# Moving the gate's bias to TensorE, the softmax denominators to ScalarE, and the statistics to a later slot, in a fused attention and mixture-of-experts kernel

## The chip, the cores and the metric

One Trainium2 chip, one core. The metric is device microseconds of one execution, as the median of several. The core has TensorE (PE, with its weight loads shown as PEld), VectorE (DVE), ScalarE (ACT), GpSimd (POOL) and SyncE (SP), which issues most DMAs.

## The reference

Two residual blocks on x (32 batches of 256 rows of 128):

```python
x = x + gnn(layernorm(x), adj)      # 8 heads of depth 16
#   scores = q @ k.T / 4 + log(adj + 1e-6); attn = softmax(scores)
#   out = (attn @ v) @ Wo.T + bo
x = x + ffn(layernorm(x))           # 8 experts of width 512, 2 per row
#   gate = x @ Wg.T + bg; the two best experts; p = softmax of their two scores
#   out = sum over the two of p[e] * (relu(x @ W1[e].T + b1[e]) @ W2[e].T + b2[e])
```

## The kernel before, in words

There are two stages. In the first, each iteration `b` of the loop `batches` handles one batch of attention and pieces of its neighbours. Every engine has its own `body(b, ...)`, whose order is the order of its queue; engines meet only at semaphores. PE, ACT and DVE go through eight groups `m` = 0..7 (two heads by half of the queries). For each, PE makes scores in psS (`scores`, two groups ahead), DVE takes their negated maximum (`nmax`), ACT exponentiates (`ex`), PE transposes (psT), DVE multiplies by the adjacency (`pT`), and PE multiplies by the values (`values`, psO, once per two groups, one pair late).

Between these stand the small steps of other batches:

- front: layernorm of a later batch. DVE takes `bn_stats` and `bn_aggr` of xin, POOL makes `rstd` and `shift` with a chain of four dependent instructions on 128x2 (add, power, two products), ACT normalises (`xn`), PE projects q and k into psQ, ACT copies, POOL splits them into bf16 pieces (`parts`, three instructions), SP stores the pieces to DRAM and loads them back spread by head into `qp` and `kp` (one store, six loads). PE needs them for `scores` of group 0 of the next batch, issued at m = 6.
- tail: output projection of batch b-1 in psR, residual `x1`, `bn_stats`/`bn_aggr` for the second layernorm, and a second four-instruction chain on POOL (`rstd2`, `shift2`), for ACT's `rows` at m = 1.
- last: gate scores of batch b-2 in psX, bias added by DVE (`gate`), `max`, `max_index`, `onehot`, ranks by PE in psR, `posn` and `base` on DVE (two additions), the denominator `den2`, `possel`, `posi`.
- end: POOL scatters the rows of batch b-3 to their experts with four indirect DMAs.

The second stage runs 136 tiles of expert work (`tiles`), which starts when everything is routed.

The `ge_apart` helper is a wait on its own instruction slot; `Chain` counts instructions of one engine so that a dependent one can wait for its predecessor.

Of the kernel before, what the change touches and what calls it, by code (L numbers as in the profile page):

```python
# [18 lines left out]
P = 128  # L19
# [10 lines left out]
SLOTS = 2  # L30
# [84 lines left out]
def adj_moe_kernel(nc, x, adj_t, Wq, Wk, Wv, Wo, bo, Wg, bg, W1t, b1t, W2t, b2, out):  # L115
# [29 lines left out]
    with ExitStack() as ctx:  # L145
# [18 lines left out]
        neg_half = sb("neg_half", [P, 2])  # L164
        minus1 = sb("minus1", [P, 2])
# [20 lines left out]
        mv = sb("mv", [P, 2, NC, 2])  # L186
        rstd = sb("rstd", [P, 2, NC])
        shift = sb("shift", [P, 2, NC])
        var_e = sb("var_e", [P, NC])
# [16 lines left out]
        mv2 = sb("mv2", [P, NC, 2])  # L206
        var2 = sb("var2", [P, NC])
        rstd2 = sb("rstd2", [P, NC])
        shift2 = sb("shift2", [P, NC])
        rows = sb("rows", [P, 2, NC, SLOTS, ROW])  # L210
        x2T = sb("x2T", [P, N])
        gate = sb("gate", [P, NC, E])
# [5 lines left out]
        base = sb("base", [P, E])  # L218
        posn = sb("posn", [P, NC, E])
# [83 lines left out]
        s_rstd2 = sem("s_rstd2")  # L303
# [4 lines left out]
        s_gate = sem("s_gate")  # L308
        s_top = sem("s_top")
        s_gexp = sem("s_gexp")  # L310
# [66 lines left out]
        def batches(eng, body, chains=()):  # L377
            pipeline(eng, body, -4, 4, (NB - 8) // 2, 2, NB + 3, chains)
# [49 lines left out]
        def _(sp):  # L428
# [7 lines left out]
            def body(b, i, par):  # L436
                if has(b, 4, NB):

                    _, q = use(i, par, 4)
                    ge_apart(sp, s_xn, b + 3)  # L440
                    ge(sp, s_xb, b + 3)
                    sp.dma_start(chunks(xin[:, q, :]), batch_of(x_v, b + 4)).then_inc(s_xin[q], DMA)
                if isinstance(b, int) and b == -4:
                    small_weights()
# [6 lines left out]
                if has(b, 2, NB):  # L451
# [4 lines left out]
                    sp.dma_start(parts_dram[q].rearrange("s p t -> p s t"), parts[:, q, :, :]).then_inc(s_store[q], DMA)  # L456

                    ge_apart(sp, s_store[q], DMA * (h + 1))
# [56 lines left out]
        def _(pool):  # L515
# [8 lines left out]
            link.count(g.memset(minus1[:, :], -1.0))  # L524
            link(g.memset(adj_eps[:, :], ADJ_EPS))
            pool.sem_inc(s_const, 1)

            def later_constants():
# [9 lines left out]
                for tile, step, n in ((base, CAP, E), (ebase, CAP, E), (iota_t, 1, NTILES)):  # L538
                    link.count(g.iota(tile[:, :], pattern=[[step, n]], base=0, channel_multiplier=0,
                                      allow_small_or_imprecise_dtypes=True))  # L540
# [22 lines left out]
            def body(b, i, par):  # L563
# [12 lines left out]
                if has(b, 3, NB):  # L576

                    h, q = use(i, par, 3)
                    ge_apart(pool, s_ln, b + 4)
                    link(g.tensor_scalar(var_e[:, :], mv[:, q, :, 1], LN_EPS, None, ALU.add))  # L580
                    link(g.tensor_tensor(rstd[:, q, :], var_e[:, :], neg_half[:, :], ALU.pow))  # L581
                    link(g.tensor_tensor(shift[:, q, :], mv[:, q, :, 0], rstd[:, q, :], ALU.mult))
                    g.tensor_tensor(shift[:, q, :], shift[:, q, :], minus1[:, :], ALU.mult).then_inc(s_rstd, 1)
                    if isinstance(b, int) and b == -3:
                        pool.wait_ge(s_w, DMA * 7)
                    pool.wait_ge(s_xin[q], DMA * (h + 1))
                    g.tensor_tensor(chunks(x1[:, tile_span((b + 3) * NC, NC)]), chunks(xin[:, q, :]),
                                    bo_bc[:, :].unsqueeze(1).broadcast_to([P, NC, D]), ALU.add).then_inc(s_xb, 1)
# [10 lines left out]
                if has(b, -1, NB):  # L599

                    ge_apart(pool, s_ln2, b)
                    ge_apart(pool, s_x2, b - 1)
                    link(g.tensor_scalar(var2[:, :], mv2[:, :, 1], LN_EPS, None, ALU.add))
                    link(g.tensor_tensor(rstd2[:, :], var2[:, :], neg_half[:, :], ALU.pow))
                    link(g.tensor_tensor(shift2[:, :], mv2[:, :, 0], rstd2[:, :], ALU.mult))
                    g.tensor_tensor(shift2[:, :], shift2[:, :], minus1[:, :], ALU.mult).then_inc(s_rstd2, 1)

            batches(pool, body, [(link, 2 * 9)])
# [23 lines left out]
        def _(act):  # L632
# [14 lines left out]
            def body(b, i, par):  # L647
                for m in range(GR):
# [9 lines left out]
                    if m == 1 and has(b, -2, NB):  # L658
                        h, q = use(i, par, -2)
                        ge(act, s_sc[q], DMA * NC * SLOTS * h)  # L660
                        ge_apart(act, s_rstd2, b - 1)
                        for c in range(NC):
                            ins = s.activation(rows[:, q, c, 0, 0:D], x1[:, tile_span((b - 2) * NC + c, 1)],
                                               ACT.Identity, bias=shift2[:, c:c + 1], scale=rstd2[:, c:c + 1])
# [19 lines left out]
                    if m == 5 and has(b, 3, NB):  # L684
# [3 lines left out]
                        for c in range(NC):  # L688
                            ins = s.activation(xn[:, q, c * D:(c + 1) * D], xin[:, q, c * D:(c + 1) * D], ACT.Identity,
                                               bias=shift[:, q, c:c + 1], scale=rstd[:, q, c:c + 1])  # L690
                        ins.then_inc(s_xn, 1)
                    if m == 6 and has(b, -2, NB):
# [4 lines left out]
                        ins.then_inc(s_gexp, 1)  # L697
# [46 lines left out]
        def _(dve):  # L744
# [16 lines left out]

            def body(b, i, par):


                for m in range(GR):
                    end, last, tail, front = has(b, -3, NB), has(b, -2, NB), has(b, -1, NB), has(b, 3, NB)
                    _, qe = use(i, par, -3)
                    _, q2 = use(i, par, -2)
                    h3, q3 = use(i, par, 3)
# [15 lines left out]
                    if m == 4 and last:  # L785
                        ge_apart(dve, s_gin, b - 1)
                        for c in range(NC):
                            link.count(v.max(top[:, c, :], gate[:, c, :]))
# [35 lines left out]
                    if m == 1 and front:  # L824
                        ge_apart(dve, s_ln, b + 3)
                        ge_apart(dve, s_xin[q3], DMA * (h3 + 1))
                        for c in range(NC):
                            link.count(v.bn_stats(stats[:, c, :], xin[:, q3, c * D:(c + 1) * D]))
# [9 lines left out]
                    if m == 3 and front:  # L838
                        link.after_apart()
                        for c in range(NC):  # L840
                            ins = v.bn_aggr(mv[:, q3, c, :], stats[:, c, :])
# [3 lines left out]
                    if m == 4 and last:  # L845
                        link.after_apart()
                        for c in range(NC):
                            link.count(v.max_index(topi[:, c, :], top[:, c, :], gate[:, c, :]))
# [338 lines left out]
```

## Time and profile before

| | us |
|---|---|
| median of 3 runs | 770.95 (770.29 to 771.91) |
| the profiled execution | 771.12 |
| its span | 769.4 |
| first stage, about | 0 to 481 |
| hand-over and routing tables, about | 481 to 493 |
| expert tiles, about | 493 to 769 |

Busy over the span: PE 87%, DVE 77%, POOL 74%, ACT 72%. The granted TensorE clock is full except at the start and between 460 and 500 us. A timeline row gives its start from the span's start, its duration, and in brackets the idle time of the engine before it with what ended it. Durations of neighbouring DVE rows overlap by some 0.08 us, so what an instruction costs its engine is the distance from its start to the next start.

### The profile page before, as it was taken

What the parts mean: (1) busy time and instruction counts of PE and PEld (TensorE: products, weight loads), DVE (VectorE), ACT (ScalarE), POOL (GpSimd) and SP (SyncE); (2) the same over time, 40 slices, a digit from 0 to 9 for tenths busy, and PEclk for the clock granted to TensorE, in tenths of its full rate; (3) what the DMA queues carried; (4) which work ended last, traced back from release to release, by engine and by line L of the source; (5) the groups of instructions that cost most, each with busy time, mean ns of one, the idle gap of its engine ahead of it and who ended that gap; (6) DMA issues with size and microseconds to landing.
All of it is one profiled execution on the core that took longest, in us unless ns stands there. A gap on an engine that the chain in (4) does not pass through costs nothing.

```text
span 769.4 us, 28560 instructions
## 1 busy us (share of the span) xinstructions
PE 672.9 (87%) x7061; PEld 584.9 (76%) x7062; DVE 594.9 (77%) x1925; ACT 554.5 (72%) x1507; POOL 570.6 (74%) x710
## 2 busy tenths in 40 slices
PE   3589889898898998989888894499999999999995
PEld 1467777677776776767777773399999999999994
DVE  1479999999999999999999995366666666666663
ACT  3468878788787888878888773277777777777772
POOL 5655877878788787887878746277878788887786
PEclk9999999999999999999999996599999999999998
DMA  1866746455464554646546561245555555555453
GB/s 55 204 172 171 209 127 169 121 151 153 123 175 121 151 148 131 174 117 153 142 130 170 150 159 50 70 61 68 72 66 69 68 69 69 69 69 67 64 69 39
DMA packets 105676, 88.76 MB, mean 115 GB/s; under 512 B 12440, under 2 KB 90912, under 8 KB 105632
## 3 DMA queue, kind: packets, MB, share of 16 engines
q1 hardware_dynamic: 80960, 68.95, 34.8%
q0 software_dynamic: 24096, 19.03, 19.0%
q8 instruction: 19, 0.31, 0.2%
q10 hardware_dynamic: 576, 0.27, 0.1%
q14 instruction: 25, 0.20, 0.1%
HBM read 51.87 MB, written 36.32 MB: 115 GB/s over the span
## 4 chain that ended last, share of the span: by engine, by line
PE 39%; POOL 16%; issue 16%; DMA 12%; DVE 11%; SPq 3%; DVEq 1%; ACT 1%; POOLq 1%; ACTq 0%
PE psS L1129 8%; PE psT L1129 7%; PE psQ L1141 7%; PE psR L1141 7%; POOL routed_rows L574 6%; DMA kp<-qk_parts 5%; DMA qk_parts<-parts 3%; DVE pT L812 3%; SPq L466 2%; PE psO L1005 2%; PE psS L981 2%; POOL parts L597 2%; POOL rest L595 2%; DMA out<-yw,xr 2%; POOL rstd L581 1%
## 5 line engine op out<-in xcount | busy, mean ns | idle before, releaser
L643 ACT ACTIVATE ex<-psS,nmax 128x256 f32<-128x256 f32 x512 | 216.0, 478 | 65.6 <-DVE nmax L774 58.5
L623 POOL DMA_INDIRECT out<-yw,xr x136 | 211.6, 1556 | 66.6 <-issue 29.1
L774 DVE TENSOR_REDUCE nmax<-psS 128x2 f32<-128x512 f32 x256 | 172.8, 675 | 36.3 <-PE psS L981 35.0
L574 POOL DMA_INDIRECT routed_rows<-rows,posi x128 | 127.2, 993 | 67.8 <-DVE posi L822 35.9
L812 DVE SCALAR_TENSOR_TENSOR pT<-adj_in,psT 128x512 f32<-128x512 f32 x256 | 170.7, 667 | 0.5 <-PE psT L990 0.4
L990 PE MATMUL psT<-ident,ex 128*128 128x128 f32 x1024 | 156.0, 274 | 0.0
L943 DVE TENSOR_SCALAR hT<-psT,b1T 128x128 f32<-128x128 f32 x272 | 83.0, 346 | 86.0 <-PE psT L1129 85.8
L990 PEld LDWEIGHTS psT<-ident,ex 128*128 128x128 f32 x1024 | 121.7, 142 | 3.9 <-issue 0.2
L981 PE MATMUL psS<-kp,qp 96*128 96x256 bf16 x512 | 100.0, 277 | 23.7 <-DMA kp<-qk_parts 22.5
L1005 PE MATMUL psO<-pT,vaug 128*32 128x128 f32 x2048 | 83.1, 280 | 25.9 <-DVE pT L812 25.8
L725 ACT ACTIVATE hT<-psS,b1T 128x128 f32<-128x128 f32 x272 | 83.8, 359 | 9.7 <-issue 6.7
L1129 PE MATMUL psS<-xrT,w1s 128*128 128x128 f32 x544 | 86.3, 282 | 0.5
L1005 PEld LDWEIGHTS psO<-pT,vaug 128*32 128x32 f32 x2048 | 48.5, 109 | 50.3 <-DVE pT L812 34.5
L735 ACT ACTIVATE w1s<-w1T 128x512 f32 x136 | 85.6, 630 | 0.0
L1129 PE MATMUL psT<-xrT,w1s 128*128 128x128 f32 x544 | 83.6, 277 | 0.0
L1129 PEld LDWEIGHTS psS<-xrT,w1s 128*128 128x128 f32 x544 | 72.2, 193 | 3.6 <-ACT hT L725 1.3
L981 PEld LDWEIGHTS psS<-kp,qp 96*128 96x128 bf16 x512 | 43.0, 99 | 39.7 <-DMA kp<-qk_parts 15.5
L1129 PEld LDWEIGHTS psT<-xrT,w1s 128*128 128x128 f32 x544 | 72.4, 194 | 0.0
L1141 PE MATMUL psR<-w2T,hT 128*128 x544 | 71.9, 275 | 0.4 <-issue 0.4
L1141 PE MATMUL psQ<-w2T,hT 128*128 x544 | 71.9, 275 | 0.0
L1141 PEld LDWEIGHTS psR<-w2T,hT 128*128 128x128 f32 x544 | 66.2, 192 | 0.6 <-issue 0.6
L1141 PEld LDWEIGHTS psQ<-w2T,hT 128*128 128x128 f32 x544 | 66.2, 192 | 0.0
(149 smaller groups left out, 1105.5 us busy)
## 6 DMA issues: line engine op xcount, KB each, us to landing
qk_parts<-parts SPq DMA_DIRECT2D x32, 384.0 KB, 2.7
xr<-routed_rows SPq DMA_DIRECT2D x136, 65.0 KB, 2.0
adj_in<-in_adj_t SPq DMA_DIRECT2D x32, 256.0 KB, 3.4
qp<-qk_parts SPq DMA_DIRECT2D x32, 192.0 KB
kp<-qk_parts SPq DMA_DIRECT2D x32, 192.0 KB
xin<-in_x SPq DMA_DIRECT2D x32, 128.0 KB, 3.4
qp<-qk_parts SPq DMA_DIRECT2D x32, 128.0 KB
kp<-qk_parts SPq DMA_DIRECT2D x32, 128.0 KB
```

The costliest lines, as they stand in the source:

```text
L574: g.indirect_dma_start(xs, bass.IndirectOffsetOnAxis(ap=posi[:, q, k:k + 1], axis=0), rows[:, q, c, s, :], None).then_inc(s_sc[q], DMA)
L623: g.indirect_dma_start(out, bass.IndirectOffsetOnAxis(ap=xr[:, v, D:D + 1].bitcast(U32), axis=0), yw[:, v, :], None, compute_op=ALU.add).t ...
L643: ins = s.activation(ex[:, m % 2, j * N:(j + 1) * N], psS[:, m % 2, j * N:(j + 1) * N], ACT.Exp, bias=nmax[:, m % 4, j:j + 1])
L725: ins = s.activation(hT[:, w, c * P:(c + 1) * P], psS[:, w, c * P:(c + 1) * P], ACT.Relu, bias=b1T[:, ds(e * FC + c, 1)])
L735: s.activation(w1s[:, w, :], w1T[:, ds(e * F, F)], ACT.Copy).then_inc(f_w1, 1)
L774: v.tensor_reduce(nmax[:, (m + 2) % 4, :], psS[:, m % 2, :].rearrange("p (j k) -> p j k", j=2), AX.X, ALU.max, negate=True).then_inc(s_max, 1)
L812: v.scalar_tensor_tensor(out=pT[:, m % 4, :].rearrange("p (j k) -> p j k", j=2), in0=adj_in[:, par, qc * N:(qc + 1) * N].unsqueeze(1) .bro ...
L981: ins = t_.matmul(psS[:, m % 2, j * N:(j + 1) * N], qp[:, q, h0 + j, qc * P:(qc + 1) * P], kp[:, q, h0 + j, :], start=True, stop=True)
L990: ins = t_.transpose(psT[:, m % 2, k * P:(k + 1) * P], ex[:, m % 2, k * P:(k + 1) * P], ident[:, :])
L1005: ins = t_.matmul(psO[r:r + VW, col:col + P], vaug[:, q, c, h0 + j, :], pT[:, (2 * g + j // 2) % 4, at:at + P], start=(c == 0), stop=(c == ...
L1129: ins = t_.matmul(h, w1s[:, w, c * P:(c + 1) * P], xrT[:, w, :], start=True, stop=True)
L1141: ins = t_.matmul(ps[:, 0:D], hT[:, w, c * P:(c + 1) * P], w2T[:, ds(e * (FC * D) + c * D, D)], start=(c == 0), stop=(c == FC - 1))
```

## The change

1. **Gate bias.** `gate_bias` (once, on DVE in iteration 0) splits bg into three bf16 pieces, in rows 0, 32 and 64 of `bg_rows`. PE adds them to psX with one more bf16 matmul per chunk; DVE's `gate` addition goes, and `max` and `max_index` read psX.
2. **Denominator.** `den2` = egap + 1 moves from DVE to ACT, behind egap.
3. **Ranks and base.** PE writes ranks and counts into psQ instead of psR, no longer waiting for the residual; one DVE addition on 128x24 replaces `posn` (128x16) and `base` (128x8).
4. **One chain.** The two POOL chains become one on 128x4 at the end of the iteration. The order on POOL becomes scatter, parts, x1, chain.
5. **Statistics later.** DVE's front `bn_stats` moves from m = 1 to m = 5 and `bn_aggr` from m = 3 to behind `pT` of m = 7, one batch further ahead; the loops start at b = -5.
6. **Rows sooner.** SP loads xin of batch b+5 between the store of the parts and the six loads.

```diff
-            pipeline(eng, body, -4, 4, (NB - 8) // 2, 2, NB + 3, chains)
+            pipeline(eng, body, -5, 4, (NB - 10) // 2, 2, NB + 3, chains)
...
@@ SP, behind the store of the parts and ahead of the six loads @@
+                if has(b, 5, NB):
+                    ge_apart(sp, s_xn, b + 4)
+                    ge(sp, s_xb, b + 4)
+                    sp.dma_start(chunks(xin[:, q, :]), batch_of(x_v, b + 5)).then_inc(s_xin[q], DMA)
...
@@ POOL, last in the body @@
+                if has(b, 4, NB) or has(b, -1, NB):
+                    lo, hi = 0 if has(b, 4, NB) else NC, 2 * NC if has(b, -1, NB) else NC
...
+                        ge_apart(pool, s_ln, b + 5)
+                        ge_apart(pool, s_xn, b + 4)
...
+                        ge_apart(pool, s_ln2, b)
+                        ge_apart(pool, s_x2, b - 1)
+                    link(g.tensor_scalar(rstd[:, lo:hi], mv[:, lo:hi, 1], LN_EPS, None, ALU.add))
+                    link(g.tensor_tensor(rstd[:, lo:hi], rstd[:, lo:hi], neg_half[:, lo:hi], ALU.pow))
+                    link(g.tensor_tensor(shift[:, lo:hi], mv[:, lo:hi, 0], rstd[:, lo:hi], ALU.mult))
+                    g.tensor_tensor(shift[:, lo:hi], shift[:, lo:hi], minus1[:, lo:hi], ALU.mult).then_inc(s_rstd, 1)
...
@@ ACT, m == 1 and m == 6 @@
-                        ge_apart(act, s_rstd2, b - 1)
+                        ge_apart(act, s_rstd, b + 4)
...
-                        ins.then_inc(s_gexp, 1)
+                        ins.then_inc(s_gap, 1)
+                        ge_apart(act, s_gap, b - 1)
+                        s.activation(den2[:, :], egap[:, :], ACT.Identity, bias=one[:, 0:1]).then_inc(s_gexp, 1)
...
@@ DVE, m == 7, ahead of pT @@
-                        link.after()
-                        v.tensor_tensor(base[:, :], psR[:, NC * E:(NC + 1) * E], base[:, :], ALU.add).then_inc(s_rin, 1)
-                        dve.wait_ge(s_gexp, b - 1)
-                        link.count(v.tensor_scalar(den2[:, :], egap[:, :], 1.0, None, ALU.add))
+                        ge_apart(dve, s_rank, b - 1)
+                        ge(dve, s_rin, b - 2)
+                        v.tensor_tensor(posn[:, q2, :, :],
+                                        psQ[:, 0:(NC + 1) * E].rearrange("p (c e) -> p c e", c=NC + 1),
+                                        posn[:, 1 - q2, NC, :].unsqueeze(1).broadcast_to([P, NC + 1, E]),
+                                        ALU.add).then_inc(s_rin, 1)
...
-                    if m == 3 and last:
-                        dve.wait_ge(s_gate, b - 1)
-                        v.tensor_tensor(gate[:, :, :], psX[:, 0:NC * E].rearrange("p (c e) -> p c e", c=NC),
-                                        bg_bc[:, :].unsqueeze(1).broadcast_to([P, NC, E]), ALU.add).then_inc(s_gin, 1)
...
@@ PE, m == 3 and m == 6 @@
+                            t_.matmul(psX[:, c * E:(c + 1) * E], x2T[:, c * P:(c + 1) * P], wgT[:, :],
+                                      start=True, stop=False)
+                            ins = t_.matmul(psX[:, c * E:(c + 1) * E], ones_bf[:, :], bg_rows[:, :],
+                                            start=False, stop=True)
...
-                        if has(b, -1, NB):
-                            pe.wait_ge(s_res, b)
+                        ge(pe, s_qk, b + 3 if has(b, 2, NB) else NB)
```

The order shows at three places of one iteration. On DVE, from `pT` of m = 6 to `possel` at the end of the batch, before:

```order
L812 SCALAR_TENSOR_TENSOR pT<-adj_in,psT 128x512
L858 BN_AGGR mv<-stats 128x2 x2
L865 TENSOR_TENSOR posn<-psR,base 128x16
L774 TENSOR_REDUCE nmax<-psS 128x2
L800 TENSOR_TENSOR base<-psR,base 128x8
L802 TENSOR_SCALAR den<-egap 128x2
L812 SCALAR_TENSOR_TENSOR pT<-adj_in,psT 128x512
L870 TENSOR_TENSOR possel<-onehot,posn 128x32
```

and with the change:

```order
L827 SCALAR_TENSOR_TENSOR pT<-adj_in,psT 128x512
L875 BN_AGGR mv<-stats 128x2 x2
L788 TENSOR_REDUCE nmax<-psS 128x2
L814 TENSOR_TENSOR posn<-psQ,posn 128x24
L827 SCALAR_TENSOR_TENSOR pT<-adj_in,psT 128x512
L853 BN_AGGR mv<-stats 128x2 x2
L881 TENSOR_TENSOR possel<-onehot,posn 128x32
L885 RECIPROCAL rows<-den 128x2
```

The additions `posn` and `base` are one, `den` is gone, and the front `bn_aggr` (L853) now stands behind `pT` of m = 7 (L827). Also on DVE, from `nmax` of group 5 on (m = 3), before:

```order
L774 TENSOR_REDUCE nmax<-psS 128x2
L812 SCALAR_TENSOR_TENSOR pT<-adj_in,psT 128x512
L831 TENSOR_TENSOR gate<-psX,bg_bc 128x16
L841 BN_AGGR mv<-stats 128x2 x2
L774 TENSOR_REDUCE nmax<-psS 128x2
L788 MAX top<-gate 128x8 x2
```

Neither the gate's addition nor the front `bn_aggr` stands there with the change, and the front `bn_stats` stands at m = 5, from `max_index` to `onehot`, so:

```order
L827 SCALAR_TENSOR_TENSOR pT<-adj_in,psT 128x512
L860 MAX_INDEX topi<-top,psX 128x8 x2
L788 TENSOR_REDUCE nmax<-psS 128x2
L827 SCALAR_TENSOR_TENSOR pT<-adj_in,psT 128x512
L843 BN_STATS stats<-xin 128x6 x2
L867 TENSOR_TENSOR onehot<-psX,topi 128x32
```

On POOL an iteration before is this, up to the parts, with the second chain (L603 to L606) behind them:

```order
L569 TENSOR_SCALAR rows<-rows 128x4
L574 DMA routed_rows<-rows,posi 67584x130 x4
L580 TENSOR_SCALAR var_e<-mv 128x2
L581 TENSOR_TENSOR rstd<-var_e,neg_half 128x2
L582 TENSOR_TENSOR shift<-mv,rstd 128x2
L583 TENSOR_TENSOR shift<-shift,minus 128x2
L587 TENSOR_TENSOR x<-xin,bo_bc 128x256
L595 TENSOR_TENSOR rest<-qk,parts 128x512
L596 TENSOR_TENSOR parts<-qk,parts 128x2x256
L597 TENSOR_TENSOR parts<-rest,parts 128x512
L603 TENSOR_SCALAR var<-mv 128x2
```

and with the change, complete:

```order
L569 TENSOR_SCALAR rows<-rows 128x4
L574 DMA routed_rows<-rows,posi 67584x130 x4
L582 TENSOR_TENSOR rest<-qk,parts 128x512
L583 TENSOR_TENSOR parts<-qk,parts 128x2x256
L584 TENSOR_TENSOR parts<-rest,parts 128x512
L592 TENSOR_TENSOR x<-xin,bo_bc 128x256
L603 TENSOR_SCALAR rstd<-mv 128x4
L604 TENSOR_TENSOR rstd<-rstd,neg_half 128x4
L605 TENSOR_TENSOR shift<-mv,rstd 128x4
L606 TENSOR_TENSOR shift<-shift,minus 128x4
L362 UNCONDITIONAL_BRANCH
```

The parts (L582 to L584) now stand straight behind the scatter, and one chain on 128x4 stands last.

## Rows read from the trace of the kernel before

**Rows 1.** Busy time by engine in three windows; instruction counts in brackets.

```profile
core 0: us, PE busy (x) PEld busy (x) DVE busy (x) ACT busy (x) POOL busy (x), PEclk, DMA share, GB/s
85.98:414.81 328.83, 293.89 (x3555) 237.12 (x3554) 314.96 (x1009) 267.83 (x722) 263.60 (x408) 1.00 0.56 146
401.14:414.81 13.67, 12.24 (x151) 9.88 (x150) 13.17 (x43) 11.14 (x32) 10.96 (x17) 1.00 0.57 146
520.00:770.00 250.00, 239.32 (x2101) 235.44 (x2099) 153.09 (x498) 173.91 (x491) 195.91 (x126) 0.99 0.52 66
```

**Rows 2.** Two DVE lines over the kernel: ns min/median/max, first and last start.

```profile
L802 DVE TENSOR_SCALAR den<-egap x32: 155/502/674, 70.0 to 479.8; 128x2 f32<-128x2 f32 x32
...
L870 DVE TENSOR_TENSOR possel<-onehot,posn x32: 176/178/192, 70.6 to 480.1; 128x32 f32<-128x32 bf16 x32
```

**Rows 3.** Timeline of DVE, one batch and its neighbours (start us, us, instruction).

```profile
207.31 0.67 DVE L812 SCALAR_TENSOR_TENSOR pT<-adj_in,psT 128x512 f32<-128x512 f32 x1
...
210.62 0.47 DVE L828 BATCH_NORM_STATS2 stats<-xin 128x6 f32<-128x128 f32 x2
...
211.02 0.67 DVE L774 TENSOR_REDUCE nmax<-psS 128x2 f32<-128x512 f32 x1
...
213.07 0.69 DVE L774 TENSOR_REDUCE nmax<-psS 128x2 f32<-128x512 f32 x1 [0.35 <-PE psS L981]
...
214.27 0.17 DVE L831 TENSOR_TENSOR gate<-psX,bg_bc 128x16 f32<-128x16 f32 x1
...
214.36 0.24 DVE L841 BATCH_NORM_AGGREGATE mv<-stats 128x2 f32<-128x6 f32 x2
...
214.51 0.66 DVE L774 TENSOR_REDUCE nmax<-psS 128x2 f32<-128x512 f32 x1
...
220.51 0.15 DVE L800 TENSOR_TENSOR base<-psR,base 128x8 f32<-128x8 f32 x1
...
220.58 0.49 DVE L802 TENSOR_SCALAR den<-egap 128x2 f32<-128x2 f32 x1
...
220.99 0.67 DVE L812 SCALAR_TENSOR_TENSOR pT<-adj_in,psT 128x512 f32<-128x512 f32 x1
...
226.76 0.69 DVE L774 TENSOR_REDUCE nmax<-psS 128x2 f32<-128x512 f32 x1 [0.35 <-PE psS L981]
```

**Rows 4.** Timeline of POOL in the same batch.

```profile
210.32 1.08 POOL L574 DMA_INDIRECT routed_rows<-rows,posi  x1 [1.17 <-DVE posi L822]
...
215.24 0.24 POOL L580 TENSOR_SCALAR var_e<-mv 128x2 f32<-128x2 f32 x1
...
215.56 0.72 POOL L581 TENSOR_TENSOR rstd<-var_e,neg_half 128x2 f32<-128x2 f32 x1
...
217.53 1.16 POOL L595 TENSOR_TENSOR rest<-qk,parts 128x512 f32<-128x512 f32 x1
...
219.89 1.16 POOL L597 TENSOR_TENSOR parts<-rest,parts 128x512 bf16<-128x512 f32 x1
```

**Rows 5.** Timeline of PE in the same batch.

```profile
208.04 0.64 PE L1005 MATMUL psO<-pT,vaug 128*32 128x128 f32 x16 [1.03 <-DVE pT L812]
...
212.65 0.38 PE L981 MATMUL psS<-kp,qp 96*128 96x256 bf16 x2
...
217.10 0.39 PE L981 MATMUL psS<-kp,qp 96*128 96x256 bf16 x2 [0.40 <-DMA kp<-qk_parts]
```

**Rows 6.** Timeline of ACT in the same batch.

```profile
206.77 0.84 ACT L643 ACTIVATE ex<-psS,nmax 128x256 f32<-128x256 f32 x2 [0.96 <-DVE nmax L774]
...
210.95 0.89 ACT L663 ACTIVATE rows<-x,shift,rstd 128x128 f32 x2
```

**Rows 7.** Timeline of SP's queue: the last load of the next batch's kp.

```profile
212.78 0.42 SPq L466 DMA_DIRECT2D kp<-qk_parts  x1
```

**Rows 8.** Timeline of DVE, batch 29.

```profile
433.08 0.69 DVE L774 TENSOR_REDUCE nmax<-psS 128x2 f32<-128x512 f32 x1 [0.69 <-PE psS L981]
...
440.38 0.68 DVE L812 SCALAR_TENSOR_TENSOR pT<-adj_in,psT 128x512 f32<-128x512 f32 x1
```

**Rows 9.** Timeline of PE while the pipeline fills.

```profile
40.68 0.61 PE L981 MATMUL psS<-kp,qp 96*128 96x256 bf16 x2 [2.63 <-DMA kp<-qk_parts]
```

More of the change, by code:

```diff
@@ L185, in adj_moe_kernel @@
         stats = sb("stats", [P, NC, 6])
[L186 to L189, printed above, removed]
+        mv = sb("mv", [P, 2 * NC, 2])
+        rstd = sb("rstd", [P, 2 * NC])
+        shift = sb("shift", [P, 2 * NC])
         xn = sb("xn", [P, 2, NC * D])
@@ L217, in adj_moe_kernel @@
         den2 = sb("den2", [P, NC])
-        base = sb("base", [P, E])
-        posn = sb("posn", [P, NC, E])
+        one = sb("one", [P, 1])
+        posn = sb("posn", [P, 2, NC + 1, E])
         possel = sb("possel", [P, NC, SLOTS, E])
@@ L436, in body @@
             def body(b, i, par):
[L437 to L444, printed above, removed]
                 if has(b, 1, NB):
@@ L524, in _ @@
             link.count(g.memset(minus1[:, :], -1.0))
+            link.count(g.memset(one[:, :], 1.0))
             link(g.memset(adj_eps[:, :], ADJ_EPS))
@@ L575, in body @@
                                                  rows[:, q, c, s, :], None).then_inc(s_sc[q], DMA)
[L576 to L588, printed above, removed]
                 if isinstance(b, int) and b == -1:
@@ L760, in small_weights, with gate_bias @@
                 dve.wait_ge(s_w, DMA * 7)
+            def gate_bias():
+                link.count(v.memset(bg_rows[:, :], 0.0))
+                link(v.tensor_copy(bg_part[:, 0, :], bg_bc[:, :]))
+                link(v.tensor_tensor(bg_rest[:, 0, :], bg_bc[:, :], bg_part[:, 0, :], ALU.subtract))
+                link(v.tensor_copy(bg_part[:, 1, :], bg_rest[:, 0, :]))
+                link(v.tensor_tensor(bg_rest[:, 1, :], bg_rest[:, 0, :], bg_part[:, 1, :], ALU.subtract))
+                link(v.tensor_copy(bg_part[:, 2, :], bg_rest[:, 1, :]))
+                for k in range(3):
+                    v.tensor_copy(bg_rows[32 * k:32 * k + 1, :], bg_part[32 * k:32 * k + 1, k, :]).then_inc(s_bg, 1)
             def body(b, i, par):
                 for m in range(GR):
-                    end, last, tail, front = has(b, -3, NB), has(b, -2, NB), has(b, -1, NB), has(b, 3, NB)
+                    end, last, tail, front = has(b, -3, NB), has(b, -2, NB), has(b, -1, NB), has(b, 4, NB)
                     _, qe = use(i, par, -3)
                     _, q2 = use(i, par, -2)
-                    h3, q3 = use(i, par, 3)
+                    h4, q4 = use(i, par, 4)
                     G = b * GR + m
@@ L785, in body @@
                     if m == 4 and last:
-                        ge_apart(dve, s_gin, b - 1)
+                        ge_apart(dve, s_gate, b - 1)
                         for c in range(NC):
-                            link.count(v.max(top[:, c, :], gate[:, c, :]))
+                            link.count(v.max(top[:, c, :], psX[:, c * E:(c + 1) * E]))
                     if m == 6 and tail:
@@ L847, in body @@
                         for c in range(NC):
-                            link.count(v.max_index(topi[:, c, :], top[:, c, :], gate[:, c, :]))
+                            ins = v.max_index(topi[:, c, :], top[:, c, :], psX[:, c * E:(c + 1) * E])
+                            if c < NC - 1:
+                                link.count(ins)
+                        ins.then_inc(s_gin, 1)
                     if m == 5 and last:
                         link.after()
+                        dve.wait_ge(s_gin, b - 1)
                         v.tensor_tensor(
@@ L881, in body @@
                         dve.wait_ge(s_late, 1)
+                        gate_bias()
             def middle():
                 for k, add in enumerate((P - 1, 0)):
-                    link.count(v.scalar_tensor_tensor(out=mid_i[:, k, :], in0=base[0:E, :], scalar=float(add),
+                    link.count(v.scalar_tensor_tensor(out=mid_i[:, k, :], in0=posn[0:E, (MID - 1) % 2, NC, :], scalar=float(add),
                                                       in1=ebase[0:E, :], op0=ALU.add, op1=ALU.subtract))
@@ L1081, in body @@
                                 for k in range(SLOTS):
-                                    t_.matmul(psR[:, c * E:(c + 1) * E], (before if c0 == c else ones_bf)[:, :],
+                                    t_.matmul(psQ[:, c * E:(c + 1) * E], (before if c0 == c else ones_bf)[:, :],
                                               onehot[:, c0, k, :], start=(c0 == k == 0),
```

90 lines of the change are left out of this document (47 added, 43 removed).

## The prediction

> **What bounds the kernel now.** I read the stages first. In 85.98:414.81 there are 24 equal iterations (408 POOL instructions, 17 in each), so one takes 328.83/24 = 13.70 us; DVE is busy for 13.17 of 13.67, PE for 12.24 [rows 1]. The expert tiles run PE at 239.3 of 250 us and nothing in them is touched [rows 1]. So the gain or loss is that of the first stage.
>
> Then I followed DVE through one iteration. `pT` of m = 7 ends at 207.31 + 0.67 = 207.98. PE starts `values` at 208.04 after 1.03 us of waiting for it, and from there on its queue has no idle time up to the scores of group 5 at 212.65 [rows 5]. DVE waits 0.35 us for these, at 213.07 [rows 3]. This stretch belongs to PE: 213.07 - 207.98 = 5.09 us, and 226.76 - 221.66 = 5.10 one iteration on [rows 3]. From 213.07 to the end of the next `pT` of m = 7 (220.99 + 0.67 = 221.66) DVE works almost without a pause: 8.59 us. The sum is the period, 13.69.
>
> In DVE's stretch one row is odd. `den`, an addition on 128x2, takes 0.49 us at 220.58, median 502 ns against a minimum of 155 [rows 2, 3]. It ends at 221.07; POOL's last parts instruction, 219.89 + 1.16, ends at 221.05 [rows 3, 4]. So DVE stands still until POOL is through. That ties the period to POOL: its scatter starts at 210.32 because `posi` comes then, and scatter, chain, `x1` and parts follow without a gap up to 221.05 [rows 4].
>
> The Trainium skill, page "SBUF — State Buffer", section "Who interferes with whom", says that `tensor_scalar` on SBUF operands can enter a mode that needs the port pair shared with GpSimd, and that the later of the two then blocks fully. The trace agrees for `den`: it ends within 0.02 us of POOL's instruction.
>
> **The change, part by part.** All costs are start to next start on DVE.
>
> *Removed from DVE's stretch.* `gate` 214.36 - 214.27 = 0.09; `bn_aggr` of the front 214.51 - 214.36 = 0.15 (it moves behind `pT` of m = 7, into PE's stretch); `base` 220.58 - 220.51 = 0.07; `den` 220.99 - 220.58 = 0.41. The wider `posn` adds about 0.01. `max` and `max_index` now read psX; `base` read PSUM in 0.15 us, so I add nothing, with 0.05 as the upper bound.
>
> *Added to it.* The front `bn_stats` at m = 5: 211.02 - 210.62 = 0.40 [rows 3]. It leaves PE's stretch, where DVE idled 0.35 anyway; that idle time becomes 0.35 + 0.40 - 0.15 = 0.60, and gives nothing back.
>
> So the stretch is 8.59 - 0.72 + 0.41 = 8.28 and the period 5.10 + 8.28 = 13.38 by this iteration. It holds a wait of PE, 0.40 us for kp [rows 5], which delays `nmax` of the next group by some tenths. Batch 29 shows the stretch without that wait, without the stall and without `bn_stats`: 440.38 + 0.68 - 433.08 = 7.98 [rows 8]. Less 0.16 for `gate` and `base` and 0.14 for `den` and a small gap at the absent `bn_aggr`, plus 0.40 and 0.01: 8.09, period 13.19. I take 13.27, a little nearer to the second since the next part removes the wait: 0.43 less than now, and 0.32 to 0.51 as bounds.
>
> *POOL's order.* The scatter ends at about 215.2, the parts start at 217.53 behind chain and `x1` [rows 4]. With the change they can start 2.3 us earlier, as soon as ACT's copies of psQ are there. The last kp load stands at 212.78, 5.4 us behind the end of the parts (221.05 - 13.68 = 207.37) [rows 4, 7]; it moves up by the 2.3 us, less about 0.4 for issuing the load of xin ahead of the six. SP is also held there by `s_xb` and `s_xn`: `x1` stands behind the parts on POOL, about 0.7 us, and the store has to land before the loads anyway, which took longer. So kp comes some 1.5 to 1.9 us sooner than now, and the 0.40 us of waiting is covered with over 1 us to spare. POOL has less to do: 17 instructions become 13, and it gets idle time instead of being full.
>
> *The chain.* It starts once the front `bn_aggr` is through, 0.15 us behind `pT` of m = 7, with 0.1 us for the semaphore. On 128x2, chain and `x1` together took 217.53 - 215.24 = 2.29 us, the power 0.72 of it [rows 4]. On 128x4 the power costs between 0.72 (all overhead) and 1.44 (all elements); `x1` is no longer in it. I take 2.1 us for the chain, at most 3.0. `rstd` is ready about 2.35 us behind `pT`; ACT starts `rows` at 210.95, 2.97 behind it [rows 6]. So it is hidden with 0.6 us to spare. The scatter may start up to half a microsecond later, which nothing waits for while POOL has idle time.
>
> *ACT.* `den2` costs one small activation, less than the 0.45 us of one of the two 128x128 `rows` [rows 6], and a wait on its input, some 0.5 us together as an estimate, in front of `ex` at m = 7, where ACT idles 0.96 us for `nmax` [rows 6]. Without that cover it would cost 0.5 us of each iteration.
>
> *PE.* Two bf16 matmuls on 8 columns behind the scores of group 5, where PE has more than a microsecond of slack, against a removed wait of the ranks for the residual: nothing.
>
> *Ends.* `gate_bias`, nine small DVE instructions at the 0.15 us of `base` [rows 3], with their waits about 1.5 us in iteration 0: behind it DVE would wait anyway, as PE waits 2.63 us for kp of the next batch [rows 9]. Nothing, at worst 1.5. Iterations 1 to 3, which have the same edits without the stall of `den` in part, some 0.9 together (an estimate, 0.3 each). From b = 28 on the front `bn_stats` and the stall are partly gone already: 0.5 for b = 28, 0.25 each for 29 to 31, and in the drain `gate`, `base` and `den` are latencies of their own on the path to the tables, about 0.5.
>
> **Sum.** 24 x 0.43 = 10.3, and 0.9 + 0.5 + 0.75 + 0.5 = 2.65 at the ends: 13.0 us less than the profiled execution, whose 771.12 us (span 769.4) is 0.17 over the median. That gives 758.1, and 757.9 against the median. With the bounds 0.32 and 0.51 per iteration the likeliest case reaches from 754.5 to 761.5, with a little for the ends.
>
> **Rivals.**
>
> *A smaller gain, 761.5 to 769.* The front `bn_stats` is 0.40 us put into the very stretch that ends last. If `den`'s stall was only waiting that DVE would have done one instruction later (for `nmax` or psT), the removed 0.41 is worth nothing and the period is 13.7 - 0.31 + 0.41 - 0.15 for kp, about 13.65: 24 x 0.05 + 2.6 gives 767. For it: in batch 29, without a stall, DVE still waits for PE, 0.69 us [rows 8]. Against: that wait is at group 5, and `pT` of m = 7 starts right behind `den`. In between lies another form: two-input instructions of DVE meeting POOL. The same section of the skill says that a DVE instruction with two SBUF inputs contends with a POOL instruction that reads SBUF. By rows: `possel` and `rows` = `rows` x egap will now stand beside the chain, and if the power held them they would lose up to 0.7 us per iteration, of which the 0.60 us of idle time before group 5 hides most: at most 0.1 to 0.3 us, 24 x 0.2 = 5, so 763. Against it: `possel` was never longer than 192 ns at a median of 178, although the chain stood beside it before too [rows 2]. Chance of a smaller gain 0.17.
>
> *A larger gain, under 754.* PE's stretch shrinks too, or `bn_stats` at m = 5 is hidden. DVE's own work would be 13.17 - 0.72 = 12.45 us, the floor; halfway there, 12.9, gives 24 x 0.8 + 2.6 = 22: 749. PE would then be busy for 12.3 of 12.9. Against: PE has no idle time in its stretch. Chance 0.11.
>
> *No measurable change, 769.4 to 772.5.* The stall of `den` moves to ACT or another wait of the same length. Chance 0.04.
>
> *Slower.* ACT's `rows` at m = 1 waits for the one chain, which now starts after `bn_aggr` of m = 7 instead of m = 6, with PE's scores of group 5 queued behind the transposes of `rows`. It decides if `rstd` comes more than about 1 us later than I estimate: 0.6 of slack on ACT and the 0.43 gained. If the power took four times as long, 2.9 us, `rows` would be 1.6 us late, the period 13.27 + 1.6 - 0.3, about 14.6: 24 x 0.9 - 2.6 makes 790. A chain of 3.0 us, my bound, would be 0.3 us late at most and stays faster. Against: four short rows on POOL, of which none grows that steeply between 128x2 and the 128x512 of the parts at 1.16 us [rows 4]. Chance 0.08 for this and for anything else on this side.
>
> **How the numbers follow.** Likeliest 0.60: 757.9. The range 752.5 to 766 takes in the likeliest, most of the smaller gain and part of the larger one, some 0.82. A change under 0.2% (1.5 us) can't be told from none. Faster 0.60 + 0.17 + 0.11 = 0.88, same 0.04, slower 0.08.
>
> **What would show it.** Right: iterations of 13.2 to 13.4 us; no DVE row near 0.5 us at m = 7; DVE's wait at group 5 about 0.6 us; no wait of PE for kp; POOL idle ahead of the chain; the parts straight behind the scatter; ACT's `rows` without a wait for `shift`. Wrong: a wait of `rows` on POOL, stretched `possel` rows, a power over 1.5 us, or a period set by some new wait in DVE's stretch, such as `max` on psX or `posn` on the ranks.

## The result: 1% slower

The changed kernel takes 778.72 us (778.43 to 779.76, four runs) against 770.62 before (769.95 to 771.91) on the same chip: a ratio of 1.0101, 95% interval 1.0087 to 1.0114. I had forecast 757.9 and 0.88 for faster. Its profiled execution has a span of 776.7, 7.3 us over that of before.

Two things went wrong, in different stages. The first table gives starts of rows, in us; hT is the tiles' first activation.

| | before | after |
|---|---|---|
| an iteration of the first stage | 13.70 | 13.71 |
| tables begin (`tab_e`) | 486.28 | 485.39 |
| first `hT` on DVE | 496.81 | 495.12 |
| first to last `hT` | 261.36 | 270.51 |

The first stage gained 1.7 us instead of 13, and the tiles, of which the change touches no line, lost 9.1.

**The first stage after.** Busy time by engine over 24 iterations and over the last of them, as [rows 1]:

```profile
87.28:416.30 329.02, 302.44 (x3603) 237.99 (x3602) 305.31 (x938) 279.68 (x745) 239.74 (x313) 1.00 0.60 146
402.59:416.30 13.71, 12.68 (x154) 10.02 (x152) 12.83 (x41) 11.68 (x32) 10.07 (x14) 1.00 0.55 138
```

DVE has 0.34 us less to do in 13.71 than before, POOL 0.9 less, and the period stands. DVE's timeline of one iteration, which answers to [rows 3]:

```profile
222.32 0.68 DVE L827 SCALAR_TENSOR_TENSOR pT<-adj_in,psT 128x512 f32<-128x512 f32 x1
222.91 0.24 DVE L853 BATCH_NORM_AGGREGATE mv<-stats 128x2 f32<-128x6 f32 x2
...
228.18 0.69 DVE L788 TENSOR_REDUCE nmax<-psS 128x2 f32<-128x512 f32 x1 [0.69 <-PE psS L994]
228.78 0.68 DVE L827 SCALAR_TENSOR_TENSOR pT<-adj_in,psT 128x512 f32<-128x512 f32 x1
229.58 0.69 DVE L788 TENSOR_REDUCE nmax<-psS 128x2 f32<-128x512 f32 x1
...
231.23 0.69 DVE L788 TENSOR_REDUCE nmax<-psS 128x2 f32<-128x512 f32 x1
231.84 0.68 DVE L827 SCALAR_TENSOR_TENSOR pT<-adj_in,psT 128x512 f32<-128x512 f32 x1
232.44 0.48 DVE L843 BATCH_NORM_STATS2 stats<-xin 128x6 f32<-128x128 f32 x2
232.95 0.19 DVE L867 TENSOR_TENSOR onehot<-psX,topi 128x32 bf16<-128x32 f32 x1
...
235.95 0.17 DVE L814 TENSOR_TENSOR posn<-psQ,posn 128x24 f32<-128x24 f32 x1
236.04 0.68 DVE L827 SCALAR_TENSOR_TENSOR pT<-adj_in,psT 128x512 f32<-128x512 f32 x1
```

and PE's scores of groups 6 and 7, of the same iteration:

```profile
229.16 0.38 PE L994 MATMUL psS<-kp,qp 96*128 96x256 bf16 x2
...
230.81 0.38 PE L994 MATMUL psS<-kp,qp 96*128 96x256 bf16 x2
```

The scores of group 6 end at 229.54 and its `nmax` starts at 229.58; those of group 7 end at 231.19 and its `nmax` starts at 231.23. The waits are too short to be printed. At group 6 DVE was free from about 229.37 (228.78 and the 0.59 that `pT` costs), so PE alone holds it there, just as at group 5. At group 7 DVE's own work, back to back from 229.58 on, is done at the same moment, so the two engines are level. Only `max`, `pT` and `max_index` stand between, which the change does not move, so I count up to group 7. PE's stretch thus reaches from `pT` of m = 7 (ends 223.00) to 231.23, 8.23 us, and DVE alone sets only the rest, 231.23 to 236.72, 5.49. One can tell such a place in a timeline by setting one engine's end beside the other's start and looking for a gap, not by the brackets.

POOL and ACT after, as [rows 4] and [rows 6]:

```profile
223.71 0.22 POOL L603 TENSOR_SCALAR rstd<-mv 128x4 f32<-128x4 f32 x1 [1.49 <-DVE mv L853]
224.01 1.04 POOL L604 TENSOR_TENSOR rstd<-rstd,neg_half 128x4 f32<-128x4 f32 x1
...
225.41 0.20 POOL L606 TENSOR_TENSOR shift<-shift,minus 128x4 f32<-128x4 f32 x1
```

```profile
226.10 0.87 ACT L663 ACTIVATE rows<-x,shift,rstd 128x128 f32 x2
```

`shift` is there at 225.61 and `rows` starts at 226.10 without a wait for it. No wait of PE for kp is left.

**The tiles after.** ACT at the first jump back of the tile loop, which unrolls 24 tiles a turn, after and then before:

```profile
556.23 0.63 ACT L738 ACTIVATE w1s<-w1T 128x512 f32 x1
559.99 0.62 ACT L728 ACTIVATE hT<-psS,b1T 128x128 f32<-128x128 f32 x2 [3.13 <-issue]
560.51 0.28 ACT L737 ACTIVATE xrT<-psX 128x128 f32<-128x128 f32 x1
560.67 0.64 ACT L738 ACTIVATE w1s<-w1T 128x512 f32 x1
```

```profile
557.71 0.63 ACT L735 ACTIVATE w1s<-w1T 128x512 f32 x1
558.84 0.63 ACT L725 ACTIVATE hT<-psS,b1T 128x128 f32<-128x128 f32 x2 [0.51 <-issue]
```

ACT stands still for 3.13 us with no semaphore to blame, and PE waits 1.69 us for its `hT`. The granted TensorE clock of 520:770 is 0.99 both before and after. A tile, `w1s` to `w1s`, takes 1.9 us; that at each of four jumps took 2.16, 2.13, 2.09 and 2.10 before and 4.44, 4.19, 4.36 and 3.93 after, 8.4 us more in all. The page's table of DMA queues has a second trace of it, in two rows of before and two of after:

```profile
q8 instruction: 19, 0.31, 0.2%
q14 instruction: 25, 0.20, 0.1%
```

```profile
q8 instruction: 22, 0.36, 0.2%
q14 instruction: 47, 0.39, 0.2%
```

Queue 14 carried 22 more packets of instructions, of 8 KB each. The cause that I set out to test is the place of ACT's code. The loops start at b = -5 and make 11 turns instead of 12, so more iterations are written out. ACT's tile loop, 333 instructions long, begins at instruction 684 of its stream instead of 586; these places are counted in the program, no view shows them.

### The profile page after: what moved, and what is told of

Its sections match the earlier page's. It is cut to its first block, busy times and chain, and to the rows that moved or that the text cites. A ratio compares the mean times of both kernels' runs of the same rounds, so it can differ in the third digit from the quotient of the medians.

```text
span 776.7 us, 28398 instructions
## 1 busy us (share of the span) xinstructions
PE 683.8 (88%) x7125; PEld 587.7 (76%) x7126; DVE 585.3 (75%) x1838; ACT 567.7 (73%) x1539; POOL 543.8 (70%) x603
## 4 chain that ended last, share of the span: by engine, by line
PE 56%; issue 16%; DVE 16%; DMA 4%; POOL 3%; DVEq 2%; ACT 1%; SPq 1%; ACTq 0%; POOLq 0%
PE psQ L1157 7%; PE psS L1145 7%; PE psT L1145 7%; PE psR L1157 7%; PE psT L1003 5%; PE psO L1018 5%; DVE pT L827 5%; PE psQ L1052 4%; PE psS L994 4%; DMA out<-yw,xr 2%; PE psX L1072 2%; DVE nmax L788 2%; DVE stats L843 2%; DVE x L807 2%; PE psR L1058 2%
## 5 line engine op out<-in xcount | busy, mean ns | idle before, releaser
L788 DVE TENSOR_REDUCE nmax<-psS 128x2 f32<-128x512 f32 x256 | 174.6, 682 | 34.0 <-PE psS L994 30.3
L827 DVE SCALAR_TENSOR_TENSOR pT<-adj_in,psT 128x512 f32<-128x512 f32 x256 | 171.8, 671 | 0.6 <-PE psT L1003 0.6
L1003 PEld LDWEIGHTS psT<-ident,ex 128*128 128x128 f32 x1024 | 120.1, 141 | 18.8 <-DVE pT L827 12.5
```

What stands on the lines that cost most here:

```text
L788: v.tensor_reduce(nmax[:, (m + 2) % 4, :], psS[:, m % 2, :].rearrange("p (j k) -> p j k", j=2), AX.X, ALU.max, negate=True).then_inc(s_max, 1)
L827: v.scalar_tensor_tensor(out=pT[:, m % 4, :].rearrange("p (j k) -> p j k", j=2), in0=adj_in[:, par, qc * N:(qc + 1) * N].unsqueeze(1) .bro ...
L1003: ins = t_.transpose(psT[:, m % 2, k * P:(k + 1) * P], ex[:, m % 2, k * P:(k + 1) * P], ident[:, :])
```

## The experiments

Twelve kernels, each timed beside the kernel before. Those with names in b_ are built on the kernel before, the others on the changed one. A pad is `act.sem_inc(s_waited, 1)`, an instruction without work.

**b_pad98**, the kernel before with ACT's code moved:

```diff
+            for _ in range(98):
+                act.sem_inc(s_waited, 1)
             act.wait_ge(s_wl, DMA * 2 * E)
```

> The kernel before, with 98 semaphore increments on ACT between the end of the batches and its tile loop, while ACT idles there. They move ACT's tile loop from place 586 to place 684 in its instruction stream, which is where the change has it (its two more unrolled iterations are 98 instructions long up to there). All other engines' code stays where it was. Theory P (place of ACT's code): ACT now stalls at each of the four jumps back of the tile loop, tiles 33, 57, 81 and 105 take about 4.2 us instead of 2.2, and the time rises by 8 to 9 us, to about 779. Rival Q (something the change does to the other engines' code, to data or to the scatters): tile stage as before, 770.6 to 771.

779.14 us, ratio 1.0116 (1.009 to 1.0143). The pads were all but hidden, with 10.9 us from `tab_e` to the first tile instead of 10.5. The tiles at the jumps took 4.04, 4.17, 4.25 and 4.09, queue 14 carried 46 packets. The slow jumps come with the place of ACT's code alone.

**a_pad158**, the same place, 158 pads on the changed kernel.

> The changed kernel, with 158 semaphore increments on ACT in the same idle place, so that its tile loop starts at 842, which is 586 + 256. Theory P, with code loaded in blocks of 256 instructions as the Trainium skill's page on the runtime says: the stalls at the jumps back go, tiles 33, 57, 81, 105 take about 2.2 us, the time falls by 8 to 9 us, to about 770. Rival Q: about 779, with tiles of 4.2 us.

773.71, ratio 1.0045 (1.0031 to 1.006). Jumps of 2.11 to 2.24, tiles 261.9, 28 packets: more code, and the stalls are gone. The pads themselves stood ahead of the first tile (15.8 us from `tab_e` instead of 9.7) and cost some 6 us there. ACT, done with its last DMA issue at 485.63, starts its first tile only here, without a releaser:

```profile
498.99 0.28 ACT L739 ACTIVATE xrT<-psX 128x128 f32<-128x128 f32 x1 [18.60 <-issue]
```

That is 13.4 us, so a pad takes at most 0.085 us. The 0.038 of the expectations below divides the 6 us that showed by all 158, though part of them was hidden.

**a_early**, the same with the front statistics back where they were:

```diff
-                    if m == 5 and front:
+                    if m == 1 and front:
...
-                    if m == 7 and front:
+                    if m == 3 and front:
```

> The changed kernel with ACT's tile loop at 842 as in a_pad158, and with the front statistics back in the slots m = 1 and m = 3 (still one batch further ahead). Theory S (in the first stage PE holds DVE up to the scores of group 7, and DVE alone is the bound from there to pT of m = 7, so bn_stats at m = 5 costs its full 0.5 us and at m = 1 nothing): iterations of 13.2 us instead of 13.72, 24 x 0.5 = 12 us less than a_pad158, about 758. Rival R (the period is held by something else that the change brought, such as PE's own queue or the late chain): iterations stay at 13.6 to 13.7 and the time is that of a_pad158.

758.36, ratio 0.9843 (0.9825 to 0.9862); the iteration is 13.11 us, 0.60 less. In its trace:

```profile
222.58 0.69 DVE L790 TENSOR_REDUCE nmax<-psS 128x2 f32<-128x512 f32 x1
...
226.86 0.68 DVE L829 SCALAR_TENSOR_TENSOR pT<-adj_in,psT 128x512 f32<-128x512 f32 x1
```

From `nmax` of group 7 to the end of `pT` of m = 7 it takes 4.96 instead of 5.49 (the `bn_stats` row has 0.51 to its next), and the other stretch 13.11 - 4.96 = 8.15 instead of 8.23, although `bn_stats` now stands in it. The 0.08 are those of the front `bn_aggr`, which is back at m = 3: PE takes 2.86 us again from the `values` behind `pT` of m = 7 to the next, in the kernel before too, against 2.94 in each iteration of the changed kernel.

**b_den**, the kernel before with the denominator on ACT.

> The kernel before with one part of the change alone: the denominator on ACT instead of DVE (ACT's tile loop at 598, inside the same 256 as 586). Prediction's step: without the stall DVE's stretch is 0.41 us shorter and iterations take about 13.3 us: 24 x 0.4 = 10 us less, 761. Rival T: DVE was let go by POOL anyway only when the next thing was due: kp, which comes from the same parts instruction of POOL, makes PE wait for it, and the iterations shrink by 0.1 us or less: 768 to 771.

764.06, ratio 0.9928 (0.9906 to 0.9951), between the two expectations. Iterations are uneven, 13.12 to 13.97, 13.5 on the mean. PE's waits for kp from 86 to 400 us rose from 8.5 to 12.1 us: POOL, without a gap from scatter to parts, now ends last, as in this row:

```profile
216.69 0.39 PE L985 MATMUL psS<-kp,qp 96*128 96x256 bf16 x2 [1.09 <-DMA kp<-qk_parts]
```

So removing the stall of `den` helps by 0.2 us an iteration of its 0.41; the rest needs POOL's new order.

**a_place77**, 77 pads in ACT's fill instead, where it idled:

```diff
+                    if isinstance(b, int) and b == -1 and m == 6:
+                        for _ in range(77):
+                            act.sem_inc(s_waited, 1)
```

> The changed kernel with 77 one-semaphore instructions on ACT, put into the fill ahead of the first exponentials, where ACT waited 7.65 us in the changed kernel. They move ACT's tile loop from place 684 to 761 of its stream. If the place of the loop is the whole cause of the slow turns, the tiles at the jumps take 2.1 to 2.2 us again instead of 3.9 to 4.4, first to last hT about 261.5 instead of 270.5, and the pads (about 0.038 us each, 2.9 us, by the changed kernel with 158 pads) are hidden: 778.7 - 9 = 769.7, within 768.5 and 771, the time of the kernel before. If the slow turns come from something else of the change, or 77 do not reach the needed place: about 778.7.

776.82, ratio 1.0079 (1.0057 to 1.0101): a miss. The jumps took 4.03, 4.29, 4.17 and 3.92, with 47 packets. I had counted in blocks of 256 instructions.

**c_best** (early statistics and those 77 pads).

> The changed kernel with the front bn_stats back at m = 1 and its bn_aggr at m = 3, and the same 77 pads in ACT's fill. The version with 158 pads ahead of the tile loop took 758.4, of which 6 us were pads between the tables and the first tile. If both causes are as I think: 752.4 (751 to 754), iterations 13.1 us, tiles 261.6 from first to last hT. If the pads there cost nothing that ends last: 758.

760.22, ratio 0.9863 (0.984 to 0.9885): iterations of 13.11, but tiles of 270.5. The same miss.

**c_den_dve**, as c_best with the denominator on DVE again:

```diff
+                        dve.wait_ge(s_gexp, b - 1)
+                        link.count(v.tensor_scalar(den2[:, :], egap[:, :], 1.0, None, ALU.add))
```

> As c_best, with the denominator back on DVE as tensor_scalar on 128x2 ahead of pT of m = 7. In the version with early statistics this place is at 226.86 us, while POOL works on the 128x4 power from 226.93 to 227.97. If DVE's tensor_scalar waits until POOL's instruction is through, den takes 0.5 to 1.1 us there, and the iteration 13.4 to 14.0: 762 to 780. If it only suffered from the long parts instructions, which are over by then, it takes 0.16 us, 0.09 on the path, and the time is 752.4 to 756.

754.48, ratio 0.9791 (0.9771 to 0.9811). `den` has no stall, and the iteration is 13.18:

```profile
L820 DVE TENSOR_SCALAR den<-egap x32: 155/158/171, 70.2 to 465.7; 128x2 f32<-128x2 f32 x32
```

It starts at 228.78, in the gap between POOL's rows, which is why it shows nothing of what the power would do to it:

```profile
228.56 0.22 POOL L603 TENSOR_SCALAR rstd<-mv 128x4 f32<-128x4 f32 x1 [0.50 <-DVE mv L878]
228.86 1.04 POOL L604 TENSOR_TENSOR rstd<-rstd,neg_half 128x4 f32<-128x4 f32 x1
```

In the new order of POOL the denominator on ACT is worth only 0.07 us an iteration (13.18 against 13.11). Faster than c_best it is for another reason: without the activations ACT's loop begins at 747, and the jumps take 2.10 to 2.24, with 27 packets.

**c_gate_dve**, as c_best with the gate bias on DVE, and no bias matmuls.

> As c_best, with the gate bias back on DVE (one addition on 128x16 at m = 3, 0.09 us start to start) and without the bias matmuls of PE and without gate_bias. If work of DVE between values of m = 7 and the scores of group 7 is free because PE sets the time there: 752 to 753.5, and up to 0.1 us per iteration less (749) if the bias matmuls stood in PE's own stretch. If DVE's work counts wherever it stands: 0.09 x 32 = 2.9 more, 755.

759.52, ratio 0.9853 (0.9831 to 0.9876), iteration 13.055 against 13.105. The 0.09 us of DVE were free where they stood; the bias matmuls cost PE 0.05.

Places of ACT's loop so far: slow at 684 and 761, not at 586, 598, 747 and 842. Counted from a multiple of 256 the good ones are 74, 86 and 235, the bad ones 172 and 249. A rule by blocks of 256 needs one unbroken stretch of good places, and between 86 and 235 lies a bad one either way round. The 8 KB packets suggested 128.

**a_place45**, the changed kernel with 45 pads in the fill.

> The changed kernel with 45 pads in ACT's fill instead of 77: ACT's tile loop at place 729. Slow turns were seen with the loop at 684 and 761, none at 586, 598, 747 and 842; a rule in blocks of 256 instructions can't hold these six. One in blocks of 128 can: in the traces the queue that carries 25 to 28 packets of instructions without slow turns and 46 or 47 with them has packets of 8 KB, 128 instructions if one has 64 bytes; the loop of 333 then lies in three blocks or in four, in three only where its place lies 70 to 107 behind a multiple of 128 (120 at most). 729 lies 89 behind one: no slow turns, 28 packets or fewer, tiles 261.5 us, 769.5 us in all (768.5 to 771). If the rule is another one: 777 or so, like 77 pads (776.8).

768.64, ratio 0.9972 (0.9962 to 0.9982), 28 packets, tiles 262.1. The rule was written down from the other six places ahead of the run; the iteration is 13.72. With the slow jumps gone the kernel is 0.3% faster than before. Not all of its 10.1 us against the changed kernel are the jumps, which give 8.4 (tiles 262.1 instead of 270.5). First `hT` also comes 1.5 us sooner, and a_place77, with its jumps still slow, was 1.9 us faster than the changed kernel; why pads in the fill should help is not known.

**d_best**, early statistics and 45 pads.

> The changed kernel with its front statistics back at m = 1 and m = 3, and 45 pads in ACT's fill. With 77 pads it took 760.2 with tiles of 270.5 us. By the blocks of 128: 751.2 (750 to 752.5), iterations 13.1 us, tiles 261.5. If 45 pads are no good place: 760.

752.30, ratio 0.9769 (0.9751 to 0.9787), iterations 13.11, tiles 261.5.

**d_pool_more**, as d_best with two unused powers on POOL:

```diff
+                    for _ in range(2):
+                        link(g.tensor_tensor(spare[:, :], half[:, :], neg_half[:, :], ALU.pow))
                     link.count(g.tensor_tensor(halves(rest), halves(qk), part_of(q, 0), ALU.subtract))
```

> As d_best, with two more powers on 128x4 (results unused) on POOL in each batch, ahead of the parts: 2.24 us more of POOL's time by the 1.04 us of the power and 0.08 between. POOL idled 0.49 and 1.10 us in each iteration of 13.1 of the version with early statistics. If that is all its slack, POOL sets the period: 13.1 - 1.59 + 2.24 = 13.75, some 26 x 0.65 = 17 us more, 768 (764 to 771), as full as POOL was in the kernel before. If transfers of kp end last again the period is longer still. If POOL's time lies off the path: 751.

797.26, ratio 1.0344 (1.0322 to 1.0366), iterations of 14.33 and 14.75 by turns, 14.54 on the mean and 0.8 more than expected. POOL waits for no other engine any more; it goes from power to power in 14.33 us:

```profile
216.33 2.15 POOL L586 TENSOR_TENSOR spare<-half,neg_half 128x4 f32<-128x4 f32 x2
...
230.66 2.14 POOL L586 TENSOR_TENSOR spare<-half,neg_half 128x4 f32<-128x4 f32 x2
```

So the 13.75 was mis-sized. It took POOL's 1.10 us ahead of the scatter for slack, and 0.85 of these still stand there, now as a wait for POOL's own `rows`. With 0.25, 0.51 and 0.26 of idle time in d_best the sum is 13.11 - 1.02 + 2.22 = 14.31. Every second iteration has 0.4 us more, most of it `<-issue` behind the chain. By the same count POOL had at most 1.17 - 0.85 = 0.3 us to give in the kernel before [rows 4], which fits the 13.5 of b_den.

POOL also holds others up. `possel` stretches, beside POOL's last parts instruction,

```profile
250.13 1.07 DVE L889 TENSOR_TENSOR possel<-onehot,posn 128x32 f32<-128x32 bf16 x1
```

```profile
249.99 1.16 POOL L589 TENSOR_TENSOR parts<-rest,parts 128x512 bf16<-128x512 f32 x1
```

and they end at 251.20 and 251.15. From 86 to 400 us PE waits for kp again (8.5 us) and for `x2T` of ACT (12.0), and `bn_stats` for xin (21.6). With POOL's queue full these waits follow its period and do not set it.

**d_gate**, as d_best with the gate bias on DVE.

> As d_best, with the gate bias back on DVE and no bias matmuls on PE. With 77 pads the iteration took 13.055 us so, against 13.105 with the bias on PE, and 759.5 us against 760.2. So: 750.5 (749.5 to 751.5), 0 to 1.5 us under d_best. If the difference of those two was chance: the same as d_best.

750.05 (749.63 to 752.05), ratio 0.974 (0.9722 to 0.9758), iterations 13.06: the fastest kernel of the study, 2.6% under the kernel before.

## Why the prediction was wrong

**The sum left out the tiles.** "The expert tiles run PE at 239.3 of 250 us and nothing in them is touched" is true of the instructions and false of the time. The ends were costed as work; that more unrolled iterations move the code behind them was no term and no rival. Measured at the four jumps it is 8.4 us, and a_place45 is 10.1 us faster than the changed kernel (778.72 and 768.64), some of it ahead of the tiles and unexplained. Without the 8.4 the time would have been 770.3, level with the kernel before. The 13 us that were forecast below it are the second error.

**The failed step in the first stage is where PE's stretch ends.** I let it end at the scores of group 5, because only that `nmax` has a wait in its row [rows 3]. It ends at group 7: 8.12 us before and 8.23 after. Before, the scores of group 6 end at 214.39 and `nmax` starts at 214.51; those of group 7 end at 216.04:

```profile
215.66 0.38 PE L981 MATMUL psS<-kp,qp 96*128 96x256 bf16 x2
```

```profile
216.10 0.67 DVE L774 TENSOR_REDUCE nmax<-psS 128x2 f32<-128x512 f32 x1
```

DVE runs back to back from 213.07 to there, so by its own rows it looks like the one that sets the time, yet PE is less than 0.1 us ahead of it. By that boundary the terms fall out like this:

- `gate` 0.09 and `bn_aggr` 0.15 were counted as gains and lay in PE's stretch: nothing (c_gate_dve). DVE's wait at group 5 grew to 0.69, with 0.60 forecast. At its new place `bn_aggr` even cost 0.08, for there it delays the `pT` that PE's next `values` needs: 226.00 - 223.06 = 2.94 against 210.89 - 208.04 = 2.85.

```profile
223.06 0.64 PE L1018 MATMUL psO<-pT,vaug 128*32 128x128 f32 x16 [0.76 <-DVE pT L827]
...
226.00 0.64 PE L1018 MATMUL psO<-pT,vaug 128*32 128x128 f32 x16
```

```profile
210.89 0.64 PE L1005 MATMUL psO<-pT,vaug 128*32 128x128 f32 x16
```

- `bn_stats` was moved out of PE's stretch, where it was free, to m = 5, one of the few places in DVE's. Its cost is 0.51 by the row, not 0.40. The 0.60 of a_early hold the 0.08 of `bn_aggr` too.
- `den` 0.41, the one addition for two (0.09 for 0.13) 0.04 and kp's 0.14 were real gains in the right place, 0.59 in all. They paid for the 0.51 of `bn_stats`, and DVE's stretch went from 5.56 to 5.49. The stall would have gone with POOL's new order alone: by c_den_dve the move to ACT is worth 0.07.
- The bias matmuls, put at nothing, added 0.05 to PE's stretch: from the scores of group 5 to those of group 6 PE takes 1.41 us in d_best and 1.36 in d_gate.

Sum: 13.69 - 0.07 + 0.11 = 13.73, measured 13.71. Of the 0.11 of PE's stretch, the terms of `bn_aggr` and the bias give 0.13.

With the boundary at group 7 and its own prices the working before the run would have given 13.69 - 0.41 - 0.07 - 0.15 + 0.40 + 0.01 = 13.47, and with the 2.65 at the ends a gain of 7.9 us for the first stage. So the boundary is worth 5 us of that miss. The mis-sized terms make the rest: `bn_stats` 0.11, `bn_aggr` 0.08, the bias 0.05. The ends gave at most 1.7 us instead of 2.65.

**What held.** The stall of `den` ended with POOL's instruction and went away. kp came in time. POOL idled 1.49 us ahead of the chain, the power took 1.04 between my 0.72 and 1.44, the chain 1.90 against 2.1, `rows` waited for nothing, ACT's 0.5 for the denominator were covered. The rival of a smaller gain comes near the measured period (13.65), but by luck: it gave nothing for the stall, which was worth its 0.41 in DVE's stretch, and counted `gate` and `bn_aggr` as gains. Its second form, the power holding `possel`, did not occur: what holds `possel` is a parts instruction, which d_pool_more brought beside it, for 0.9 us at a time. The slower rival, a late chain, did not occur; the run was slower for a cause I had not listed.

The Trainium skill, page "Runtime: NRT & Kernel Launch", section "Instruction fetch mechanics", has what would have led there: instruction memory is refilled block by block, and a taken branch whose target is outside the window held stalls for a fetch. The trace agrees in kind: 3.13 us `<-issue` on ACT at the jump, and 47 packets. It differs in size: no rule by the 256 instructions of the Trainium skill's block fits the places above, with 747 good between 684 and 761, and one by 128 fits them all, here on ACT.

## What to carry to other kernels

When a change unrolls more or fewer iterations, look at where every loop behind it lands on each engine, and at the packets of the instruction queues; a few pads in idle time cost nothing here and are a test. Before an idle time is called slack, take off what the engine needs there for itself: of POOL's 1.10 us it was 0.85. Before an instruction is priced, decide for each stretch which engine sets it by comparing one engine's end with the other's start (within 0.1 us), since a wait too short for a bracket still binds. Moving work out of an engine's free stretch costs its whole length even if the total falls.

## What the runs showed of the hardware

- ACT's loop of 333 instructions stalled about 2.1 us at each jump back when it began at 684 or 761 in the stream, and not at 586, 598, 729, 747 and 842. All seven fit blocks of 128 instructions with the loop lying in three of them or in four; how the blocks are aligned is known only to within some 13 places, and why four are too many was not tried. PE's and DVE's loops moved too, and at the places that a_place45 gives them the jumps cost what they did before (2.09 to 2.24 us a tile). That the stall is a fetch of instructions is read from the packets and the missing releaser; no run shows it directly.
- A DVE instruction with both inputs in SBUF (`possel`, 128x32) was held by POOL's `parts` to its end, 1.07 us instead of 0.18; `den` (one input, [rows 2]) likewise, up to 0.67 in the kernel before. POOL's power does not do this to `possel`: in d_best it takes 0.18 in the middle of one, and so the chain beside it costs nothing. Whether the power would hold `den` was not seen.

```profile
227.48 0.18 DVE L884 TENSOR_TENSOR possel<-onehot,posn 128x32 f32<-128x32 bf16 x1
```

```profile
226.96 1.04 POOL L604 TENSOR_TENSOR rstd<-rstd,neg_half 128x4 f32<-128x4 f32 x1
```

- An instruction of ACT that only increments a semaphore took at most 0.085 us (a_pad158), and 77 of them in an idle stretch of 7.85 us delayed nothing (first `ex` at 28.34 in a_place77, 28.47 in the changed kernel).
- POOL's power took 0.72 us on 128x2 and 1.04 on 128x4, against 0.20 for a product on the same 128x4.
- POOL's first scatter started 0.85 to 0.94 us behind the end of POOL's own `rows` instruction where no other engine held it (d_pool_more). Where a wait for DVE is printed instead (1.17 in [rows 4]), most of it is this same time.
